# Rows of the score stacks permuted, so that each stack transfer writes every seventh partition

## What was changed

The rows of the two stacks are permuted, the same way in both, so a product sums the same terms in another order. A part is now spread over every seventh partition: `rows_of(part, count)` gives the partitions part, part+7, part+14 and so on. Parts 0, 1, 2 are the three groups of 16 rows with q and k; parts 3, 4 are the relative terms' high rows, 5, 6 their low rows. The mask rows move from 104..107 to 101..104; rows 108 and 109 stay. Each of the ten transfers of a unit writes as many bytes and partitions as before, in the same place of SP's list, with a partition step of 7 in place of 1. The constant rows of `k_stack` are written by four transfers of 16 rows in place of two (48 and 14 rows), and the counts that are waited for follow (80 in place of 48). The host's constant array is laid out to match.

```diff
+PARTS = 7
+R_MASK, R_MAX = PARTS * WS + 3, PARTS * (WS + 1) + 3
 ROWS_Q, ROWS_K = R_MAX, R_MAX + 2
+R_WINDOW = PARTS * HD
+
+def rows_of(part, count):
+    return slice(part, part + PARTS * (count - 1) + 1, PARTS)
...
-                for lo, hi in ((R_RHI, 6 * HD), (6 * HD, ROWS_K)):
-                    sp.dma_start(k_stack[par][lo:hi, :, :].bitcast(F32), const_rows[lo:hi, :].unsqueeze(1)
-                                 .broadcast_to([hi - lo, HEADS, TOK])).then_inc(s_rows[par], 16)
+                for part in range(3, PARTS):
+                    sp.dma_start(k_stack[par][rows_of(part, HD), :, :].bitcast(F32), const_rows[rows_of(part, HD), :]
+                                 .unsqueeze(1).broadcast_to([HD, HEADS, TOK])).then_inc(s_rows[par], 16)
...
-                    for at in (R_QQ, R_QQ + HD):
-                        sp.dma_start(q_stack[n % 2][at:at + HD, :, :].bitcast(F32),
+                    for at in (0, 1):
+                        sp.dma_start(q_stack[n % 2][rows_of(at, HD), :, :].bitcast(F32),
                                      q_hi[:, :, :].bitcast(F32)).then_inc(s_qdh, 16)
...
-                    sp.dma_start(q_stack[n % 2][at:at + WS, :, :].bitcast(F32),
+                    sp.dma_start(q_stack[n % 2][rows_of(3 + w, WS), :, :].bitcast(F32),
                                  rel_hi[:, w, :, :].bitcast(F32)).then_inc(s_rdh[w], 16)
...
-                        pe.wait_ge(s_rows[n], 48)
+                        pe.wait_ge(s_rows[n], 80)
```

More of the change, by code:

```diff
@@ L38 @@
 NV = 3
-R_QQ, R_QLO, R_RHI, R_RLO, R_MASK, R_MAX = 0, 2 * HD, 3 * HD, 3 * HD + 2 * WS, 3 * HD + 4 * WS, 3 * HD + 4 * WS + 4
+PARTS = 7
+R_MASK, R_MAX = PARTS * WS + 3, PARTS * (WS + 1) + 3
 ROWS_Q, ROWS_K = R_MAX, R_MAX + 2
+R_WINDOW = PARTS * HD
+def rows_of(part, count):
+    return slice(part, part + PARTS * (count - 1) + 1, PARTS)
 C_N1W, C_N1B, C_N2W, C_N2B, C_FC1, C_QKB, C_VB, C_N1WK, COLS = 0, 2, 4, 6, 8, 14, 18, 20, 22
@@ L228, in _ @@
             for par in range(2):
-                for lo, hi in ((R_RHI, 6 * HD), (6 * HD, ROWS_K)):
-                    sp.dma_start(k_stack[par][lo:hi, :, :].bitcast(F32), const_rows[lo:hi, :].unsqueeze(1)
-                                 .broadcast_to([hi - lo, HEADS, TOK])).then_inc(s_rows[par], 16)
-                sp.dma_start(q_stack[par][R_MASK:R_MAX, :, :].bitcast(F32), const_rows[0:4, :].unsqueeze(1)
+                for part in range(3, PARTS):
+                    sp.dma_start(k_stack[par][rows_of(part, HD), :, :].bitcast(F32), const_rows[rows_of(part, HD), :]
+                                 .unsqueeze(1).broadcast_to([HD, HEADS, TOK])).then_inc(s_rows[par], 16)
+                sp.dma_start(q_stack[par][R_MASK:R_MASK + 4, :, :].bitcast(F32), const_rows[R_WINDOW:R_WINDOW + 4, :].unsqueeze(1)
                              .broadcast_to([4, HEADS, TOK])).then_inc(s_rows[par], 16)
@@ L257, in stack_q @@
                     sp.wait_ge(s_qlo, n + 1)
-                    sp.dma_start(q_stack[n % 2][R_QLO:R_QLO + HD, :, :].bitcast(F32),
+                    sp.dma_start(q_stack[n % 2][rows_of(2, HD), :, :].bitcast(F32),
                                  q_lo[:, :, :].bitcast(F32)).then_inc(s_qdl, 16)
@@ L264, in stack_k @@
                     sp.wait_ge(s_ko, n + 1)
-                    for at in (0, 2 * HD):
-                        sp.dma_start(k_stack[n % 2][at:at + HD, :, :].bitcast(F32),
+                    for at in (0, 2):
+                        sp.dma_start(k_stack[n % 2][rows_of(at, HD), :, :].bitcast(F32),
                                      k_hi[:, :, :].bitcast(F32)).then_inc(s_kdh, 16)
@@ L269, in stack_k @@
                     sp.wait_ge(s_klo, n + 1)
-                    sp.dma_start(k_stack[n % 2][HD:2 * HD, :, :].bitcast(F32),
+                    sp.dma_start(k_stack[n % 2][rows_of(1, HD), :, :].bitcast(F32),
                                  k_lo[:, :, :].bitcast(F32)).then_inc(s_kdl, 16)
@@ L275, in stack_rel @@
                 sp.wait_ge(s_st, max(HEADS * (n - 1), 0))
-                at = (R_RHI, R_RLO)[low] + w * WS
                 if low == 0:
                     sp.wait_ge(s_rhi, 2 * n + w + 1)
-                    sp.dma_start(q_stack[n % 2][at:at + WS, :, :].bitcast(F32),
+                    sp.dma_start(q_stack[n % 2][rows_of(3 + w, WS), :, :].bitcast(F32),
                                  rel_hi[:, w, :, :].bitcast(F32)).then_inc(s_rdh[w], 16)
@@ L282, in stack_rel @@
                     sp.wait_ge(s_rlo, 2 * n + w + 1)
-                    sp.dma_start(q_stack[n % 2][at:at + WS, :, :].bitcast(F32),
+                    sp.dma_start(q_stack[n % 2][rows_of(5 + w, WS), :, :].bitcast(F32),
                                  rel_lo[:, w, :, :].bitcast(F32)).then_inc(s_rdl[w], 16)
@@ L760, in times_v_out @@
                     for par in range(2):
-                        dve.wait_ge(s_rows[par], 48)
+                        dve.wait_ge(s_rows[par], 80)
                 dve.tensor_copy(av_t[:, g, :], VB[:, 0:TOK]).then_inc(s_avo, 1)
@@ L1075 @@
     rows = np.zeros((P, TOK), np.float32)
-    rows[window, t] = 1
-    for at in (R_RHI, R_RLO):
-        rows[at + r % WS, t] = 1
-        rows[at + WS + c % WS, t] = 1
+    rows[R_WINDOW + window, t] = 1
+    for at in (3, 5):
+        rows[PARTS * (r % WS) + at, t] = 1
+        rows[PARTS * (c % WS) + at + 1, t] = 1
     rows[R_MASK:R_MASK + 4] = np.where(window == np.arange(4)[:, None], 0, NEG)
```

## The computation

```
attn  = einsum('bqc,bkc->bqk', q * scale, k)
rel_h = einsum('bhwc,hkc->bhwk', r_q, Rh)      # of the key's row in the window
rel_w = einsum('bhwc,wkc->bhwk', r_q, Rw)      # of the key's column
attn  = (attn + rel_h[..., :, None] + rel_w[..., None, :])
attn  = softmax(attn) ; out = attn @ v
```

## The kernel as it stood

| | |
|---|---|
| time, median of 3 runs | 735.71 us (732.31 to 735.79) |
| the profiled execution | 735.78 us, its span 734.2 us |
| mean granted clock of PE | 0.851 of full speed |
| busy share of the span | PE 76%, PEld 67%, DVE 50%, ACT 36%, POOL 18% |
| DMA | 40.91 MB in the span, mean 56 GB/s |
| stack transfers for a unit | 10: six of 192 KB, four of 168 KB |

### One profiled run, no edit

How to read it: one execution, slowest core, us unless ns; L and a number is a source line. 1 busy time by engine, 2 the same in 40 slices (tenths; PEclk the granted TensorE clock), 3 DMA queues, 4 the chain that set the end, 5 groups by cost and what they waited for, 6 DMA issues and landing times.

```text
span 734.2 us, 12101 instructions
## 1 busy us (share of the span) xinstructions
PE 555.5 (76%) x4448; PEld 490.9 (67%) x4448; DVE 367.5 (50%) x924; ACT 262.5 (36%) x526; POOL 129.1 (18%) x317
## 2 busy tenths in 40 slices
PE   2857493959689595949959595959879595948875
PEld 2756372859588584939858595859678584946665
DVE  2337262736557373725737273745647372726311
ACT  2210131443526152441615243442626152424532
POOL 1102020213112121211212121212112120211200
PEclk9855585989989897977979797998989797979987
DMA  7961717080804334180533417080715234160200
GB/s 171 229 107 26 79 22 85 1 104 1 102 4 68 38 51 55 28 120 2 70 35 50 55 26 81 2 104 2 87 18 72 34 51 54 27 79 2 67 12 11
DMA packets 29641, 40.91 MB, mean 56 GB/s; under 512 B 5727, under 2 KB 14351, under 8 KB 29583
## 3 DMA queue, kind: packets, MB, share of 16 engines
q1 hardware_dynamic: 29583, 40.15, 38.7%
HBM read 6.57 MB, written 1.57 MB: 11 GB/s over the span
## 4 chain that ended last, share of the span: by engine, by line
PE 51%; DMA 27%; SPq 14%; issue 3%; DVE 2%; ACT 2%; POOL 0%; DVEq 0%; ACTq 0%
DMA q_stack<-rel_lo 25%; PE by_key L950 7%; PE by_query L935 6%; PE back L800 6%; PE back L1010 6%; PE front_b L906 5%; PE times_v L960 5%; PE front_a L906 5%; PE front_a L800 4%; SPq L279 3%; PE front_b L800 3%; SPq L266 2%; SPq L254 2%; SPq L283 2%; PE back L976 1%
## 5 line engine op out<-in xcount | busy, mean ns | idle before, releaser
L739 DVE TENSOR_REDUCE row_max<-by_query 128x2 f32<-128x512 f32 x192 | 131.9, 687 | 218.0 <-PE by_query L935 216.7
L935 PE MATMUL by_query<-k_stack,q_stack 108*128 108x256 f32 x384 | 93.0, 327 | 138.0 <-DMA q_stack<-rel_lo 131.9
L935 PEld LDWEIGHTS by_query<-k_stack,q_stack 108*128 108x128 f32 x384 | 66.0, 212 | 152.2 <-issue 142.8
L509 ACT ACTIVATE probs<-by_key 128x512 f32<-128x512 f32 x192 | 106.3, 590 | 100.5 <-PE by_key L950 100.2
L1010 PE MATMUL back<-w,hid 128*128 128x192 f32 x384 | 88.1, 379 | 0.0
L950 PE MATMUL by_key<-q_stack,k_stack 110*128 110x256 f32 x384 | 82.1, 310 | 1.6 <-ACT probs L509 1.3
L1010 PEld LDWEIGHTS back<-w,hid 128*128 128x128 f32 x384 | 76.6, 229 | 0.3
L474 ACT ACTIVATE k_hi<-front_a,qk_bias 96x256 fp32r<-96x256 f32 x32 | 13.3, 464 | 174.5 <-PE front_a L800 174.5
L950 PEld LDWEIGHTS by_key<-q_stack,k_stack 110*128 110x128 f32 x384 | 57.3, 191 | 7.9 <-ACT probs L509 6.0
L800 PE MATMUL back<-xn_hi,w_hi 128*128 128x256 f32 x192 | 56.3, 303 | 6.3 <-ACT hid L527 3.4
L960 PE MATMUL times_v<-probs,v_ones 128*32 128x256 f32 x768 | 54.1, 401 | 0.0
(11 more groups left out here) (133 smaller groups left out, 983.5 us busy)
## 6 DMA issues: line engine op xcount, KB each, us to landing
q_stack<-q_hi SPq DMA_DIRECT2D x32, 192.0 KB, 6.8
k_stack<-k_hi SPq DMA_DIRECT2D x32, 192.0 KB, 10.4
q_stack<-rel_hi SPq DMA_DIRECT2D x32, 168.0 KB
q_stack<-rel_lo SPq DMA_DIRECT2D x32, 168.0 KB
q_stack<-q_lo SPq DMA_DIRECT2D x16, 192.0 KB, 3.9
k_stack<-k_lo SPq DMA_DIRECT2D x16, 192.0 KB, 4.7
X<-in_x SPq DMA_DIRECT2D x8, 192.0 KB, 9.5
out<-X SPq DMA_DIRECT2D x8, 192.0 KB, 2.5
```

The lines of the kernel that those rows point to most:

```text
L509: act.activation(probs[h % NP], KB[h % 2][:, :].rearrange("p (k t) -> p k t", k=2), ACT.Exp).then_inc(s_ex, 1)
L739: dve.tensor_reduce(row_max[:, h, :], QB[:, :].rearrange("p (a t) -> p a t", a=TILES), AX, ALU.max).then_inc(s_smax, 1)
L935: last = pe.matmul(QB[:, a * TOK:(a + 1) * TOK], q_stack[n % 2][0:ROWS_Q, h, a * P:(a + 1) * P], k_stack[n % 2][0:ROWS_Q, h, :], start=Tru ...
```

## Timing with the edit

Faster: a run takes 20.6% less time than it did.

The changed kernel takes 582.61 us, the median of 4 runs (581.74 to 587.23), against 735.75 us before (4 runs, 732.31 to 736.92). The ratio is 0.7937, with a 95% interval of 0.7887 to 0.7988: a fifth less time.

The account below looks back on a forecast made before the run. PE was taken as the bound but for one stall per unit. 734.2 less 125.4 of stall and 31 of slow clock, plus 4 of new waits, made 581.8 us of span, with 1.6 outside 583 us; range 560 to 625.

Parts of the forecast that it names:

- the slow clock: After each PE stall the clock stands at 0.50 for a while; units 2 to 15 regain 31 us, bounds 20 to 40.
- the waits for `rel_lo`: PE's `by_query` waits for the low relative terms once per unit, 131.9 us in all; 125.4 us were to go.
- new small waits: Thin margins at the batch and on SP were to add 4 us over 14 units, bounds 0 to 28 us.
- The margin of 0.8 us at the batch: In a regular unit the tenth transfer was to be in at 366.04 us, 0.8 us before PE asks for it.
- signs named for being right: `rel_lo` waits under 15 us, DMA share well under 1 at over 200 GB/s, `q_lo` landing under 3.2 us, clock 1.00.
- The landing: Each stack transfer, the tenth included, was to land 2.8 us after its issue; the tenth took 11.40 us before.
- reach: Destinations reaching over 106 partitions were to get the 128-partition rate, 335 GB/s for 118: 0.58 us a transfer for 1.67.
- The estimate from the skill's page: From 27.2 GB/s a port: 0.9 us a transfer, tenth 1.3 us later, 0.5 us stall a unit, sum 7 us higher.
- Not enough: Rival, 8 in 100: the batch gets faster but reading source rows may limit it; 666 us at 165 GB/s.
- Nothing changes: Rival, 5 in 100: time per byte comes from something else all ten transfers share; tenth lands at 11.4 us, 736 us.
- SP pays for the step: Rival, 3 in 100: issues with a partition step take long on SP; at 2.0 us an issue, 776 us.
- The four issues more at the start: Constant rows: four more issues on SP before unit 0's batch, 3.5 us; bounds nothing to 3.5 us on unit 0.

Follow-up runs that it names:

- e_late: The changed kernel with 12 tiny transfers issued by SP ahead of each unit's batch from unit 2 on: 716.7 us, ratio 0.9729.
- e_ports: Copies alone, no computation: eleven cases of two transfers, varying row count and step; 16 rows took 16.2 us with step 1, 9.1 with step 7.
- moving batch: The e_batches batch with step 7 whose set of rows moves by one row from transfer to transfer: 9.5 us.
- e_pairs: Kernel before, q/k groups 0 and 1 with step 2 in partitions 0 to 31, group 2 and relative parts with step 5: 584.6 us, ratio 0.7915.
- e_blocks: Kernel before, q/k groups with step 3 in partitions 0 to 47, relative parts with step 4 in 48 to 103: 650.95 us, ratio 0.888.
- e_batches: Copies alone: six batches of ten 192 KB transfers, only destination rows differing; 18.5 us for neighbours, 10.8 for step 7 on one set.

## Review

### Why the prediction was right

The mechanism was right where the time is made: ten transfers in one queue, slow by where they land, and one stall a unit that goes whole, with the slow clock behind it. That the number came within half a microsecond is luck. Against the forecast the waits for `rel_lo` fell by 3.9 us less (121.5 for 125.4) and the clock gave 2 us less (29.0 for 31); PE's other idle time, which was to grow by 4 us, shrank by 2.1 (178.7 - 55.1 - 121.5).

**The bound.** That nothing stood close behind the one stall was the reading that carried most, and it held. 121.5 of 131.9 us of waits for `rel_lo` went (125.4 forecast), the regular period became 29.87 us (30.0), and the new small waits in the middle are about 1.4 us on `hid` (4 us allowed). The margin of 0.8 us at the batch was enough. Of the signs named for being right, one failed plainly: the clock was to stay at 1.00 to the end of unit 15, and fell behind unit 7's stall.

**Which units keep a stall.** Of the 10.4 us left, 4.45 are unit 7's. The prediction did not have this term at all: the row of the load of 768 KB in that batch is there in the trace before too, and I had read only unit 8's batch and the short units 2 and 15. Unit 2 kept 2.8 us (1.7 forecast), unit 15 kept 1.2 (1.4), and units 0 and 1, in the start, 1.7 us together (3.4 allowed), which makes up for a part of unit 7's miss. In unit 2 the landing was the term that was off, 4.24 us in place of 2.8 (chain that ended last); why that transfer took longer is open:

```profile
100.61 4.24 DMA q_stack<-rel_lo
```

**The clock.** 31 us were forecast for it, 20 to 40 as bounds. Of the 152.6 us of span, 121.5 are stalls; the rest is 31.1 us, which also holds the new small waits and whatever the start gained. PE's busy time fell by 29.0, which is the clock's own share. e_late, made for it, gives 2.4 us a unit against my 2.2.

**The landing.** Forecast 2.8 us; measured 2.7 for the first of a batch and 2.9 to 3.0 for later ones. The number was right and its reason was wrong. I had put spreading down to reach, and taken the rate of a load to 128 partitions for it. e_ports shows that how far the rows reach does not count and that the map of ports sorts the short cases from the long, and that two large transfers with step 7 run no faster than with step 2. In the moving batch the engines move 278 GB/s at share 0.93, so 192 KB cost them 0.66 us of full work, by estimate, where I had 0.58; SP's spacing of 0.76 us is still longer, and that is why no queue builds up. That no port has more than two engines is enough for it, as e_pairs and e_blocks show between them. That the set of rows changes from transfer to transfer helps in e_batches (9.5 against 10.8 us); the kernel was not run without it.

**The estimate from the skill's page.** 0.9 us a transfer, with 0.5 us of stall kept in each unit, is too high for the changed kernel: its eighth and ninth transfer take only 0.3 us longer to land than the first, and the regular units keep no stall. Ten transfers to one set of rows come nearer to it; in e_batches they end 10.8 - 9.5 = 1.3 us later than with a moving set. The page's map of rows to ports, on the other hand, told the long cases of e_ports and e_batches from the short; it did not foretell that step 7 in large transfers is no faster than step 2, though it reaches 14 ports in place of eight.

**The rivals.** "Not enough" did not come true, but it is not refuted in its reason: reading has a limit (18.1 us from 16 neighbours), and two large transfers from 96 rows to step 7 move 239 GB/s with all engines busy, near the 231 GB/s that this rival took. The kernel's batch asks for no more than 219. (By the rival's own formula the range is left at about 218 GB/s and not at 185: 625 - 583 is 3.0 us a unit, of which 2.2 are clock; 0.8 us of stall is a transfer of 0.90 us.) "Nothing changes" fell. "SP pays for the step" fell: the tenth issue starts 6.80 us after the first, 6.85 before. The four issues more at the start showed no loss: unit 0's `by_query` came at 44.87 us, 50.87 before. Whether it would have come earlier without them was not tried.

### What to carry to other kernels

A transfer inside the chip that moves many rows to few should write rows that lie behind different ports, and a run of such transfers should not put the same engines together each time; a row order costs nothing, as a sum over partitions doesn't care. Two engines to a port can be enough if the issues are no faster than that; count the whole queue ahead of the last transfer, not that transfer alone. Don't expect the rate of a load to 128 partitions from it: copies from 96 rows moved at most 278 GB/s here, in the windows shown. When PE waits once in a period, price the slow clock behind the wait too, and look for the odd period, where a load stands in the same queue.

### What was unexpected of the hardware

- Reading depends on the rows as writing does: two transfers of 768 KB from 16 neighbouring rows took 18.1 us, from 16 rows with step 7 10.1 us, to the same destination.
- Rows 32 apart get in each other's way, as on one port of the map: four destination rows with step 32 took 9.0 us, with step 36 6.5 us.
- Four destination rows behind one port and sixteen behind four take the same time, 16.2 us, at 28 and 111 GB/s. A port with four engines on it moves 28 GB/s whether one or four such ports are in use.
- A stall shorter than the kernel's 7.81 us lowered the clock too; the one of 1.21 us did not. In the changed kernel the clock stood at the lower level for 3.4 us behind unit 7's stall of 4.45 us. Behind e_blocks' stall of 2.59 us its mean was 0.64 over 4.7 us. Behind unit 15's stall of 1.21 us in the changed kernel it stayed at 1.00. In that order (windows, columns as in the earlier trace rows):

```profile
262.08:265.50 3.42, 3.42 (x12) 3.38 (x13) 1.42 (x4) 0.24 (x1) 0.80 (x3) 0.51 0.02 5
177.30:182.00 4.70, 4.70 (x22) 4.56 (x22) 1.93 (x4) 0.10 (x1) 0.80 (x3) 0.64 0.00 0
506.12:509.00 2.88, 2.88 (x28) 2.22 (x28) 2.37 (x5) 0.00 (x0) 0.80 (x3) 1.00 0.02 5
```
